# Reordering the ramp of a cross-attention and FFN kernel: first-batch stacks on TensorE, scores 13 turns ahead

## The edit

- In the ramp, the mask rows that feed the stacks are loaded from ScalarE's queue instead of GpSimd's. VectorE does the normalisation and the first q and k before most of the work on the table, and the diagonals of the table are made by ScalarE. TensorE runs dummy matmuls between the first real ones.
- All four pairs of batch 0's stacks are made by TensorE and ScalarE. The other two pairs, which DMAs wrote, become entries of the ring in turns 1 to 4.
- Scores run 13 turns ahead instead of 11, with more steps in the first 8 turns. The job for the next batch's first v moves from turn 4 to 11.
- The maxima's DMAs, but for the first, are issued by GpSimd. Their turns become 5, 11, 19, 27 and 3, 11, 19.
- The second one-hot of a group is made ahead of its turn's step, the first one behind it as before.

```diff
-WARM = 32
+WARM, KEEP = 28, (0, 4, 4, 5)
...
-LEAD = 11
+LEAD = 13
...
-FIRST_STEPS = ((8,), (9,), (10, 11), (12, 13), (14, 15))
-NEXT_JOBS = {4: "v", 7: "q", 9: "k", 19: "v", 23: "q", 25: "k"}
-MAX_TURNS = (5, 13, 21, 29)
-
-LOOK_TURN = [1 + n * (B * TURNS - 3) // (LOOKS - 1) for n in range(LOOKS)]
+FIRST_STEPS = ((8,), (9,), (10, 11), (12, 13), (14, 15), (16,), (17, 18), (19, 20))
+EARLY = 5
+FIRST_STACKS = {1: ("ks", 2), 2: ("qs", 2), 3: ("ks", 3), 4: ("qs", 3)}
+NEXT_JOBS = {7: "q", 9: "k", 11: "v", 19: "v", 23: "q", 25: "k"}
+MAX_TURNS = ((5, 11, 19, 27), (3, 11, 19))
+
+LOOK_TURN = [2 + n * (B * TURNS - 4) // (LOOKS - 1) for n in range(LOOKS)]
...
-    return [("mask", 0, 0), ("k", 0, 0), ("q", 0, 0)] + stacks[0:2] + steps + [("max", 0, 0)] + stacks[2:4]
+    return [("k", 0, 0), ("q", 0, 0)] + stacks[0:2] + steps + [("max", 0, 0), ("mask", 0, 0)] + stacks[2:4]
...
     if b == 0 and m < len(FIRST_STEPS):
         made += [("step", b, n) for n in FIRST_STEPS[m]]
+        if m in FIRST_STACKS:
+            name, s = FIRST_STACKS[m]
+            made.append((name, b, s))
...
-    if m in MAX_TURNS and not (last and m == MAX_TURNS[-1]):
-        s = MAX_TURNS.index(m) + 1
+    if m in MAX_TURNS[b]:
+        s = MAX_TURNS[b].index(m) + 1
         made.append(("max", b + s // 4, s % 4))
...
-    return LOOK_TURN[2 * k - 3] + 1 + t if k > 1 else t
+    return LOOK_TURN[2 * k - 3] + 1 + t if k > 1 else 1 + t
...
+    def max_rows(eng, n):
+
+        half, g2 = n % 4 // 2, n % 2
+        drained(eng, ("max", n // 4, n % 4))
+        for part in range(2):
+            eng.dma_start(qs[MAXROW + 4 * part:P:64, half, 2 * g2:2 * g2 + 2, :],
+                          mt[:, g2, part, :]).then_inc(max_in if n else max_first, 16)
+
+    def maxima_in(eng, n):
+
+        eng.wait_ge(max_in if n else max_first, 32 * max(n, 1))
...
         low = parts_of(*e)[:, 1, :]
+        if e in HELD:
+            drained(eng, (e[0] + "s", 0, 1))
...
-            stack(0, 2, 0)
...
-                    if turn in (6, 14, 22):
-                        s = turn // QTURNS + 1
-                        max_rows(b * 4 + s, s // 2, s % 2)
...
-                    if turn == 30 and not last:
-                        max_rows(b * 4 + 4, 0, 0)
...
-            pool.wait_ge(ones_set, 1)
-            for b in range(B):
-                pool.dma_start(num[b:P:32, 0, :], mask[b, :, :].to_broadcast([4, T])).then_inc(mask_in, 16)
...
-            for k in range(5):
-                load_indices(k)
-            pool.wait_ge(mrow_out, 16 * (2 * MASKS + B))
-            for s in (2, 3):
-                spread_mask(pool, 0, s)
-            for k in range(5, FIRST_GROUPS + IDXS):
...
+            for k in range(FIRST_GROUPS + IDXS):
...
+                    if turn - 1 in MAX_TURNS[b]:
+                        max_rows(pool, b * 4 + MAX_TURNS[b].index(turn - 1) + 1)
...
+            def make_diagonals():
+
+                act.wait_ge(diag_set, 1)
+                for part in range(2):
+                    for t in range(LQ):
+                        ins = act.activation(diag[:, part, t, :], eye[:], ACT.Copy, scale=lutw[:, part, t:t + 1])
+                ins.then_inc(diag_rdy, 1)
...
+            load_weight("k", 0)
+            act.wait_ge(ones_set, 1)
+            for b in range(B):
+                act.dma_start(num[b:P:32, 0, :], mask[b, :, :].to_broadcast([4, T])).then_inc(mask_in, 16)
+            load_weight("q", 0)
+            act.dma_start(b_sb[:], bqk).then_inc(bias_in, 16)
             act.dma_start(lut_b[:, 0, :], lut.to_broadcast([P, LUT])).then_inc(small_in, 16)
-            load_weight("q", 0)
-            load_weight("k", 0)
-            act.dma_start(b_sb[:, 0:2], bq).then_inc(bias_in, 16)
-            act.dma_start(b_sb[:, 2:4], bk).then_inc(bias_in, 16)
...
+                    for e in entries_of(b, m):
+                        if e in BY_ACT:
+                            take_stack(e)
...
             take_stack(("ks", 0, 0))
-            make_words(act, 0)
             take_stack(("qs", 0, 0))
-            for k in range(1, 4):
+            for k in range(4):
                 make_words(act, k)
+            make_diagonals()
+            for e in FIRST[-2:]:
+                take_stack(e)
             for e in HELD[:2]:
                 raise_part(e)
-            for e in FIRST[-2:]:
-                take_stack(e)
+            for cuts, e in enumerate(HELD[:2]):
+                copy_high(e, 2 + cuts)
             for k in range(4, FIRST_GROUPS):
                 make_words(act, k)
             act.wait_ge(blank_out, 16)
...
-                for part in range(2):
-                    for t in range(LQ):
-                        ins = dve.tensor_scalar(diag[:, part, t, :], eye[:], lut_q[:, 1 + part, t:t + 1],
-                                                weight[:, 0:1], ALU.mult, ALU.mult)
-                ins.then_inc(diag_rdy, 1)
+                dve.tensor_scalar(lutw[:], lut_q[:, 1:3, :], weight[:, 0:1], None, ALU.mult).then_inc(diag_set, 1)
...
+            table_pick()
+            mask_parts()
+            norm_stats(0)
             table_scale()
-            mask_parts()
-            table_pick()
-            norm_stats(0)
-            table_parts()
-            full(("mask", 0, 0))
-            dve.tensor_copy(mcol[:].rearrange("p b j -> p (b j)"), place_of(("mask", 0, 0))[:, 0:B * 4]
-                            ).then_inc(ring_out, 1)
             normalise(0)
-            table_unscale()
-            table_weights()
-            dve.wait_ge(bias_in, 32)
+            dve.wait_ge(bias_in, 16)
             take_rows(0, 0, 0, "k")
             cut_high(("k", 0, 0), 0)
             cut_low(dve, ("k", 0, 0), 0)
             take_rows(0, 0, 0, "q")
             cut_high(("q", 0, 0), 1)
             cut_low(dve, ("q", 0, 0), 1)
+            table_picked()
+            table_parts()
+            table_weights()
             table_diagonals()
             for n in range(QTURNS):
                 maxima(0, n)
             take_max(0, 0)
+            full(("mask", 0, 0))
+            dve.tensor_copy(mcol[:].rearrange("p b j -> p (b j)"), place_of(("mask", 0, 0))[:, 0:B * 4]
+                            ).then_inc(ring_out, 1)
...
+                    for k in range(1, GROUPS):
+                        if hot_turn(k, 1) == b * TURNS + m:
+                            hot(k, 1)
...
-                        else:
+                        elif name in ("q", "k"):
...
-                        for t in range(2):
-                            if hot_turn(k, t) == b * TURNS + m:
-                                hot(k, t)
+                        if hot_turn(k, 0) == b * TURNS + m:
+                            hot(k, 0)
+                    if m == 0 and not last:
+                        table_unscale()
...
-                pe.wait_ge(parts_rdy, 1 + (name == "q"))
-                pe.wait_ge(hi_out, 1 + (name == "q"))
+                pe.wait_ge(parts_rdy, 1 + (name == "q") + 2 * (s // 2))
+                pe.wait_ge(hi_out, 1 + (name == "q") + 2 * (s // 2))
...
-                    if n % QTURNS == 0 and by_dma(b, s):
-                        pe.wait_ge(stack_in[s], by_dma(b, s) * NSTACK)
-                        pe.wait_ge(mask_set[s], by_dma(b, s) * 32)
+                    if n % QTURNS == 0 and b > 0:
...
-            for _ in range(WARM):
-                pe.matmul(ps_j[:], zeros[:, 0:P], zeros[:, 0:T], start=True, stop=True)
-            for e in FIRST:
+            def keep_warm(times):
+
+                for _ in range(times):
+                    pe.matmul(ps_o[:], zeros[:, 0:P], zeros[:, 0:T], start=True, stop=True)
+
+            keep_warm(WARM)
+            for n, e in enumerate(FIRST):
                 fill(e)
+                if n < len(KEEP):
+                    keep_warm(KEEP[n])
                 if e[0] == "step" and e[2] in (1, 3, 5):
                     held = HELD[e[2] // 2]
                     project(*held).then_inc(hold_done, 1)
             project(*HELD[3]).then_inc(hold_done, 1)
             pe.wait_ge(hold_out, 2)
-            pe.wait_ge(diag_rdy, 1)
 
...
-                    early = b == 0 and m < len(FIRST_STEPS)
+                    early = b == 0 and m < EARLY
...
-                        pe.wait_ge(max_in, (b * 4 + (s + 1)) * 32)
+                        maxima_in(pe, b * 4 + s)
```

More of the change, by code:

```diff
@@ L150, in batches, with build @@
         body(b, b % 2, last=b == B - 1)
-def build(nc, x, ctx, mask, wq, bq, wk, bk, wv, bv, lut, idx, out):
+def build(nc, x, ctx, mask, wq, bqk, wk, wv, bv, lut, idx, out):
     xmid = nc.dram_tensor("xmid", [B, C, T], F32, kind="Internal").ap()
-    mask_rows = nc.dram_tensor("mask_rows", [B, 2, 2 * D, T], F32, kind="Internal").ap()
+    mask_rows = nc.dram_tensor("mask_rows", [2, 2 * D, T], F32, kind="Internal").ap()
     den_rows = nc.dram_tensor("den_rows", [2, H // 2, T], F32, kind="Internal").ap()
@@ L161, in build, with layer @@
         with ExitStack() as st:
```

(82 more changed lines are left out.)

3 lines of the change are left out of this document (1 added, 2 removed).

## What the kernel has to compute

```python
# per batch: x [256, 512] (channels, time), ctx [256, 512], mask [1, 512]; 16 heads of 16 channels
def xattn(target, source, mask, Wq, bq, Wk, bk, Wv, bv):
    q = Wq @ target + bq;  k = Wk @ source + bk;  v = Wv @ source + bv
    dot = einsum('hdt,hds->hts', q, k) / 4
    m = mask[:, None] * mask[None, :]
    dot = m * dot - (1 - m) * 1e6
    return einsum('hts,hds->hdt', softmax(dot, -1) * m, v)

def ffn(x, lut, gate_idx, up_idx, down_idx):      # weights are lut[idx], lut has 16 entries
    h = silu(x @ lut[gate_idx].T) * (x @ lut[up_idx].T)     # 512 -> 1376
    return h @ lut[down_idx].T                              # 1376 -> 512

x = x + xattn(layernorm(x), ctx, mask, ...)
out = x + ffn(layernorm(x), ...)
```

## Baseline

| | before |
|---|---|
| median of 3 runs (range) | 322.5 us (321.5 to 325.57) |
| the profiled execution's own time | 323.8 us |
| its span, slowest core | 322.0 us |
| TensorE / VectorE / ScalarE / GpSimd busy | 283.0 / 199.8 / 148.8 / 70.3 us |
| 20 to 30 us: TensorE busy, granted clock | 7.83 us, 0.50 |
| 50 to 65 us: TensorE, VectorE busy | 10.33 us, 12.80 us |
| 145 to 155 us: TensorE busy, granted clock | 6.96 us, 0.73 |
| `xn<-x`, `cm<-ctx`: issue to landing, median of 2 | 5.4 us, 7.1 us |

### Profiler output for the unedited kernel

One profiled execution on the slowest core, in us unless ns is written; L12 is line 12 of the kernel. 1 busy time (PEld: TensorE's weight loads), 2 busy tenths in 40 slices (PEclk: granted clock), 3 DMA queues, 4 the chain that ended last, 5 costly groups with the idle time before them and its releaser, 6 DMA issues.

```text
span 322.0 us, 6075 instructions; the slowest of 8 cores (315.4 to 322.0 us)
## 1 busy us (share of the span) xinstructions
PE 283.0 (88%) x2421; PEld 144.9 (45%) x2421; DVE 199.8 (62%) x330; ACT 148.8 (46%) x215; POOL 70.3 (22%) x104
## 2 busy tenths in 40 slices
PE   8648978599988899996999969999899989999895
PEld 3215453343332433331333323323688845888642
DVE  1685899858795697883688947738065470344400
ACT  1016065244886486773779748787611102111100
POOL 7031313031331222536112430015024000000000
PEclk9956999779999999997799989999999999999999
DMA  5541968516379552779666735341121100000000
GB/s 123 158 132 43 320 204 279 182 34 198 93 256 298 174 186 94 253 166 332 198 197 205 241 103 166 143 121 56 50 69 43 58 0 35 33 2 0 2 32 33
DMA packets 22919, 42.74 MB, mean 133 GB/s; under 512 B 4612, under 2 KB 6604, under 8 KB 22892
## 3 DMA queue, kind: packets, MB, share of 16 engines
q1 hardware_dynamic: 16316, 27.81, 26.2%
q0 software_dynamic: 4768, 13.63, 15.1%
q10 hardware_dynamic: 1808, 0.93, 1.2%
HBM read 16.84 MB, written 2.51 MB: 60 GB/s over the span
## 4 chain that ended last, share of the span: by engine, by line
PE 62%; DVE 17%; issue 6%; ACT 5%; DMA 5%; SPq 4%; POOL 0%; DVEq 0%
PE ps_j L1110 12%; PE ps_g L1255 9%; PE ps_u L1255 9%; PE ps_d L1267 9%; PE ps_o L1178 7%; DVE mx L859 5%; PE ps_s L1118 5%; DVE onehot L870 4%; PE ps_t L1118 3%; ACT probs L718 3%; DMA num<-mask 2%; DMA qs<-mt 2%; PE ps_s L1096 2%; PE ps_s L1091 2%; SPq L388 2%
## 5 line engine op out<-in xcount | busy, mean ns | idle before, releaser
L859 DVE TENSOR_REDUCE mx<-ps_s 128x2 f32<-128x1024 f32 x64 | 77.5, 1220 | 32.1 <-PE ps_s L1118 32.0
L1110 PE MATMUL ps_j<-onehot,diag 128*32 128x512 fp8e4 (+1 forms) x1056 | 71.6, 393 | 10.5 <-DVE onehot L870 6.9
L718 ACT ACTIVATE probs<-ps_t 128x1024 f32<-128x1024 f32 x64 | 65.4, 1022 | 30.9 <-PE ps_t L1118 30.0
L870 DVE TENSOR_SCALAR onehot<-spread,bits 128x1024 uint32<-128x1024 uint32 (+1 forms) x66 | 50.6, 773 | 8.1 <-PE ps_j L1110 6.2
L723 ACT ACTIVATE w<-ps_j 128x512 f16<-128x512 f32 (+1 forms) x66 | 39.0, 591 | 23.8 <-PE ps_j L1110 23.1
L1110 PEld LDWEIGHTS ps_j<-onehot,diag 128*32 128x32 f16 x1056 | 23.3, 97 | 46.8 <-issue 17.1
L553 POOL DMA_DIRECT2D idx_sb<-idx x33 | 20.4, 620 | 95.5 <-ACT words L405 95.3
L1178 PE MATMUL ps_o<-probs,vt 128*17 128x512 f32 x256 | 34.0, 605 | 0.3
L1118 PE MATMUL ps_t<-qs,ks 64*128 64x512 f32 x128 | 29.3, 455 | 5.0 <-DMA qs<-mt 2.8
L769 ACT ACTIVATE sil<-ps_g,scales 128x256 f32<-128x256 f32 (+1 forms) x22 | 10.4, 473 | 49.7 <-PE ps_g L1255 49.7
L1255 PE MATMUL ps_g<-xt,w 128*128 128x256 f16 (+1 forms) x264 | 32.4, 273 | 0.9 <-ACT xt L757 0.9
(11 more groups left out here) (135 smaller groups left out, 227.0 us busy)
## 6 DMA issues: line engine op xcount, KB each, us to landing
spread<-words SPq DMA_DIRECT2D x64, 256.0 KB, 4.3
idx_sb<-idx POOLq DMA_DIRECT2D x32, 256.0 KB, 3.8
qs<-qp SPq DMA_DIRECT2D x12, 128.0 KB, 3.8
ks<-kp SPq DMA_DIRECT2D x12, 128.0 KB, 4.3
xn<-x SPq DMA_DIRECT2D x2, 512.0 KB, 5.4
cm<-ctx SPq DMA_DIRECT2D x2, 512.0 KB, 7.1
num<-o_sb SPq DMA_DIRECT2D x32, 32.0 KB
rows<-x POOLq DMA_DIRECT2D x4, 256.0 KB, 2.9
```

Source lines behind the costliest of these rows:

```text
L718: act.activation(probs[:, g % 2, 2 * pp:2 * pp + 2, :], ps_t[:], ACT.Exp, scale=0.25).then_inc(exp_done, 1)
L859: dve.tensor_reduce(mx[:, s % 2, col:16:8], place_of(("step", b, n)), X, ALU.max).then_inc(ring_out, 1)
L870: ins = dve.tensor_scalar(onehot[:, k % 2, t, :, 0:n], half, (3, 1)[t], bits16[:].bitcast(U32), (ALU.logical_shift_left, ALU.logical_shift ...
L1110: ins = pe.matmul(ps_j[Q * g:Q * g + Q, 0:wide], diag[:, part, e, :], ones[:, e // 2:2 * wide:2], start=e == 0, stop=e == LQ - 1)
```

## On the chip

Run time went up by 1.8%.

The changed kernel took 328.81 us (327.68 to 330.05, median of 4 runs) where the kernel before took 322.38 us: a ratio of 1.0182, with a 95% interval of 1.0102 to 1.0262. It became slower by 1.8%, 6 us; the forecast was 311 us.

A forecast was written before the change was run, and what follows sets the result against it. The ramp was taken as bound by a chain of transfers and VectorE work, the turns by TensorE. Sum: 322.5 - 9 - 1 + 5 - 4 - 2 = 311.5 us; predicted 311 us, between 304 and 318.

The forecast's parts named there:

- the gain in the ramp: Up to the stacks: mask on a quicker queue, statistics from about 7 us, table work behind q and k; 9 us gained.
- The price of the stacks: Four more stacks on TensorE, 2.6 us each, 10 us in all; about half hides in idle time, 5 us lost.
- the case against it: Extra stacks block both ring places, all 10 us show, maxima held some 6 us, ramp gains only 6 us: about 325 us.
- dummy matmuls: In the ramp: another 1 us saved, since TensorE ran at 0.50 of its clock from 20 to 30 us.
- The maxima: In the turns: the 6.67 us wait for the maxima goes away with another queue and an earlier turn; 4 us gained.
- The one-hot: In the turns: of the 6.9 us of TensorE's waits for the one-hot, 2 us gained.

## Review

### Why the prediction was wrong

**The cause of the slowdown.** The kernel is 1.8% slower mainly because four stacks of batch 0 moved from DMAs to TensorE and ScalarE, while the gain in the ramp that was to pay for them did not come. With the stacks alone put back the kernel took 1.0011 times the time of before (0.9969 to 1.0053), against 1.0182: they cost 5.5 us. A later start of the lookups cost 4.3 us. Each such difference between two kernels is uncertain by some 3 us, so which of the two is larger is not shown. TensorE's waits in the trace before list none for the DMAs that the stacks replace. In the new place three of the four stacks wait for VectorE to empty one of two ring places (3.3 us together on the slowest core), they take 1.7 to 2.7 us each on TensorE, and they need four copies on ScalarE in the turns and two more ahead of turn 0's exponential.

**The price of the stacks was near, in part by luck.** The prediction took 5 us, half of 10 us of TensorE's work, for these stacks; 5.5 us were measured. But its 2.6 us for a stack were read in the ramp, where TensorE's granted clock was 0.50, and in the turns most took 1.7 us; it named the wait for the ring only as the case against it; and it put all of the 5 us into the turns, while 2.2 us fall ahead of turn 0, on ScalarE. The 5.5 us are also net of a loss: with the stacks put back, the granted clock from 48 to 60 us was 0.57 to 0.62 on all cores, and a lookup there took 1.90 us instead of 1.05 us.

**The step that failed is the ramp.** The prediction counted 10 us there: VectorE waited for the mask until 10.5 us, a quicker queue would let the statistics begin at about 7 us and gain 9 us up to the stacks, and dummy matmuls would save another microsecond. On the average of the cores the statistics began at 12.2 us (14.2 before) and the first scores came 4.1 us earlier, but turn 0, the first of the 64 turns, started at 47.45 us after and 47.43 us before: a gain of nothing, and of 2.2 us with the stacks undone. Two readings were wrong.

The queue was not what held the mask. It took 8.00 us from issue to landing on GpSimd's queue and landed at 10.2 us again from ScalarE's, issued from 1.46 us on; with the load of the context, and the one behind it, held back until the mask had landed, it landed by 5.4 us. The Trainium skill, "DMA: Bandwidth & Descriptors", section "Issuing engines are not separate DMA queues", says that DMAs run on the same 16 DMA engines and interleave whichever engine started them; the trace agrees, with 10.2 us from another queue and 5.4 us with less traffic. VectorE also need not have waited: with the work on x, which began at 5.3 us on one core, put ahead of the work on the mask, turn 0 came 3.9 us earlier and the kernel was 4.2 us faster (1.0051 against 1.0182).

And a gain at the first scores is not one at turn 0. In the single run in which the mask did land by 5.4 us, the first scores came 7.4 us earlier than before the change, near the 9 us of the prediction, but turn 0 only 3.6 us. In the changed kernel 4.1 us shrank to nothing. The two copies for the stacks are some 2.2 us of that: so much earlier did turn 0 start with the stacks put back. The rest lies behind the maxima of the first eight steps: ScalarE's work on the second half of k and q began 1.3 us behind them before and 6.5 us behind them after, since the diff puts the copies of two stacks ahead of it. No run put this order back alone, so that it costs the rest is argued, not shown. No run took the dummy matmuls away either: the granted clock from 20 to 30 us rose from 0.50 to 0.89 on the slowest core, but whether this brought the microsecond is open. What gain does reach turn 0 is worth nearly its full length at the end: of the 3.9 us with x first, 3.75 us were left at the last turn.

**A cost that the prediction did not see: the turn at which the lookups start.** The diff moves it from 1 to 2. With that alone undone the kernel took 1.0048 times the time of before (1.0012 to 1.0084), 4.3 us less than the changed kernel. The same 66 lookups in one turn fewer make five turns with two lookups instead of four, and such a turn was 0.8 to 2.1 us longer unless it stood beside another wait, as turn 31 did in the old spacing. The turns with two lookups could have been counted from the diff.

**The maxima: the gain came, but not from the queue.** Predicted were 4 us from another queue and an earlier turn, taken from a row of 6.67 us for their DMA. That is the time of the transfer; TensorE's own wait for it was 2.8 us on the slowest core before and 0.7 to 2.1 us on the others. Two borders, from turn 31 to 32, where the batches change, and from 47 to 48, became 4.5 us shorter together (6.30 and 5.71 us before, 4.58 and 2.95 us after). But no gain of the queue is seen: with these DMAs back in SyncE's queue the time was 1.0162 (1.0077 to 1.0246), which does not differ from 1.0182. With the scores 11 turns ahead and the maxima's turns of before, and these DMAs still on GpSimd, TensorE waited 12.5 us, because the maxima stood behind GpSimd's row stores, and the kernel took 1.0476. So the scores 13 turns ahead and the earlier turns of the maxima are together worth 9.5 us in this kernel, though batch 0's turns become 3.7 us longer with them; no run parts the two. These 3.7 us the prediction did not have either.

**The one-hot.** Predicted 2 us; with the second one-hot behind its step again TensorE's wait of 7.0 us for it was back, and the kernel was 3.0 us slower (1.0276, 1.0211 to 1.0341), which is at the edge of what these runs can tell apart.

**The sum.** Ahead of turn 0 the ramp gains 2.2 us with the stacks undone, the borders 4.5 us, the one-hot 3.0 us; the stacks cost 5.5 us, the lookups 4.3 us, the larger lead 3.7 us in batch 0. That makes a loss of 3.8 us, of the 6 us measured. The terms come from kernels that differ in one part each, need not add up, and are uncertain by some 3 us each, so the 2 us that are left say nothing. Moving the first v from turn 4 to 11 makes no difference that these runs show (with the move undone 1.0136, 1.0077 to 1.0195).

### What to carry to other kernels

Before moving work from DMAs to engines, see whether anything waits for those DMAs; here TensorE did not, and the work went into the place where the ring was already full. Price a wait by the waiting engine's row, not by the length of the transfer. A late landing says that a transfer was slow, not why: look at what else is in flight, and at what the waiting engine could do meanwhile, before changing the queue. Follow a gain to the point where it must arrive, through the order of every engine on the way. When a range of turns is shifted by one, list the turns that get two jobs, because they can cost more than the change was meant to bring.

### What was not expected of the hardware

Two one-hots in a row on VectorE took 1.4 us, but 2.4 us when GpSimd ran an element-wise operation at the same time, as the timeline after shows:

```profile
90.54 2.44 DVE L879 TENSOR_SCALAR onehot<-spread,bits 128x1024 uint32<-128x1024 uint32 x2
90.72 1.71 POOL L429 TENSOR_TENSOR qp<-qp 128x512 f32<-128x512 f32 x1 [5.64 <-DVE qp L824]
...
102.98 1.41 DVE L879 TENSOR_SCALAR onehot<-spread,bits 128x1024 uint32<-128x1024 uint32 x2
```

The Trainium skill, "Advanced Engine Details and Errata", section "VectorE Performance Modes", says that VectorE's second port is shared with GpSimd and that the two block each other in VectorE's two-port modes; the extra 1.0 us agrees with it, though no run here took GpSimd's operation away and no trace shows VectorE's mode.

TensorE's granted clock did not follow the loss. Between 48 and 60 us it was 0.94 to 1.00 of full speed on the eight cores before the change and 0.86 to 0.90 after it on all but one (0.57); with the stacks back on DMAs it was 0.57 to 0.62 on all, near the 1.2 GHz level, and that kernel was faster than the changed one.
